# A graph layer's second pass over its edges: sigmoid by table instead of exponential and logarithm, batches of four pairs, the product on VectorE

## The chip, the cores and the metric

One core of a Trainium2 chip runs the program. The metric is device time in microseconds of one execution; the median of several executions counts.

## What is computed

Two layers over a graph of 3125 nodes and 103125 edges, 64 features, everything float32. The edges come sorted by their destination. The first layer is the one that matters here:

```python
h = relu(layernorm(x))
total = concat([h[src], h[dst], edge_attr], 1) @ W_full + b_full      # (103125, 128)
total = batch_norm(total, bn1_g, bn1_b)                               # over all edges
filter_fea, core_fea = split(total, 2, axis=1)
nbr_msg = sigmoid(filter_fea) * softplus(core_fea)                    # (103125, 64)
atom_update = segment_sum(nbr_msg, dst, 3125)
x = x + softplus(h + batch_norm(atom_update, bn2_g, bn2_b))
```

The second layer takes `h = relu(layernorm(x))` again, multiplies it by a 64x64 matrix, and sums it over the edges with weights from the degrees of the nodes.

## The kernel before

Batch norm needs the mean and variance of all totals before a single message can be made, so the first layer goes over the edges twice. The edges are cut into groups of 1024 (101 groups, the last one short), and groups into two halves of 512.

**First pass** (lines 392 to 621). Per group GpSimd gathers the rows of `h` by source with eight indirect DMAs, TensorE transposes them together with the edge features, multiplies by the weights and adds the destination's part by a one-hot product. ScalarE copies the result from PSUM (`totals`, line 553) and issues one DMA that writes the group's 128 x 1024 totals to `total_d` in DRAM, one row of 4 KB for each of the 128 output features (line 560). VectorE takes the statistics. TensorE, VectorE and ScalarE also count edges per pair of nodes for the third pass.

**Between the passes** (lines 639 to 722) VectorE turns the statistics into a scale and an offset for each feature and lays them out twice over 128 partitions: `filt` for the filter features, `core` for the core features. A flag `bounded_i` says whether the values are small enough for the plain form of the functions (it is 1 for these inputs). SyncE has by then issued the first loads of the second pass.

**Second pass** (lines 832 to 1037). Its unit is a pair of groups, 51 in all, the last of one group. Partitions 0 to 63 hold the first halves of the two groups, 64 to 127 the second halves, so a pair is two tiles of 128 x 1024: `Ft` (filter) and `Ct` (core). All engines run loops over pairs with two buffers for each tile; `pipelined` (line 75) writes such a loop, with a lag for each part.

- SyncE (`load`, `load_totals`, line 633) issues four DMAs per pair, each over 64 partitions with rows of 2 KB, once ScalarE has read the slot.
- ScalarE (`exps`, `sigmoid`, `both_logs`, lines 938 to 957) computes everything with exponential and logarithm, so that one table set serves for all. Per pair: the exponential of the filter, the exponential of the core, one logarithm of 1 + x over both (2048 columns), and of the filter's logarithm once more the exponential with a minus sign. That last result is the sigmoid.
- GpSimd (`multiply`, line 1000) makes the product `msg_t`.
- TensorE (`transposes`, line 1022) turns it to edges by features in PSUM, 8 transposes per pair.
- VectorE (`by_edge`, line 919) copies it to `msg`; `hots_fit` (line 780) builds one-hots of each edge's destination within a window of 64 nodes that begins at the group's first node; `adds_fit` (line 788) adds the finished windows to `agg`, whose place it reads from `base_i` into a register.
- TensorE (`products`, line 809) multiplies messages by one-hots, 16 products per pair, into the two window banks.

A flag `fits_i` says whether each group's nodes lie within a window; else a general form loops over all windows. Third pass: dense products with the counts (lines 1176 to 1382).

The plain form of the functions on ScalarE:

```python
nc.scalar.activation(low_f[...], Ft[...], ACT.Exp, bias=filt[:, 1:2], scale=filt[:, 0:1])
nc.scalar.activation(low_c[...], Ct[...], ACT.Exp, bias=core[:, 1:2], scale=core[:, 0:1])
nc.scalar.activation(logs[...], low[...], ACT.Ln, bias=1.0)
nc.scalar.activation(sig[...], sig[...], ACT.Exp, scale=-1.0)
```

Of the kernel before, what the change touches and what calls it, by code (L numbers as in the profile page):

```python
# [26 lines left out]
P = 128  # L27
SLOTS = 8
GROUP = P * SLOTS
HALF = GROUP // 2  # L30
WIN = 64
# [3 lines left out]
CAP = 40.0  # L35


def build_gnn(nc, x, src, dst, edge_attr, w_full, b_full, bn1_g, bn1_b, bn2_g, bn2_b, w1, b1, out):
# [81 lines left out]
    total_d = nc.dram_tensor("total_d", (D, NG * GROUP), fp32).ap()  # L120
# [3 lines left out]
    with ctx:  # L124
# [221 lines left out]
        with ExitStack() as st:  # L346
# [45 lines left out]
            with nc.Block() as block:  # L392
# [139 lines left out]
                def _(a):  # L532
                    a.sem_inc(tot_sb, LEAD)
                    for u in range(2):
                        a.sem_inc(tot_out[u], 16)
# [30 lines left out]
                    a.wait_ge(tot_out[0], 16 * (PAIRS + 2))  # L566
                    a.wait_ge(tot_out[1], 16 * (PAIRS + 1))
# [58 lines left out]
        filt, core = sb("filt", [P, 3]), sb("core", [P, 3])  # L626

        W2 = [P, 2, 2, HALF]
        pairs_of_totals = ExitStack()
        Ft, Ct = sb("Ft", W2, fp32, pairs_of_totals), sb("Ct", W2, fp32, pairs_of_totals)  # L630
        total_in = [sem(f"total_in{b}") for b in range(2)]

        def load_totals(sp, b, k, nu):
            for tile, f0 in ((Ft, 0), (Ct, F)):
                for h in range(2):
                    from_ = total_d[f0:f0 + F, ds(k * (2 * GROUP), nu * GROUP)].rearrange("f (u h e) -> f h u e", u=nu, h=2)
                    sp.dma_start(tile[h * F:(h + 1) * F, b, 0:nu, :], from_[:, h, :, :]).then_inc(total_in[b], 16)

        with ExitStack() as st:
# [3 lines left out]
            aff = sb("aff", [D, 3], fp32, st)  # L643
# [7 lines left out]
            twice = psum("twice", [P, 2, 3], st)  # L651
            gb_in, bn, rt, halved, aff_in = sem("gb_in"), sem("bn"), sem("rt"), sem("halved"), sem("aff_in")
            with nc.Block() as block:
                @block.sync
                def _(sp):
                    sp.dma_start(gb[:, 0:1], bn1_g.rearrange("(f a) -> f a", a=1)).then_inc(gb_in, 16)
                    sp.dma_start(gb[:, 1:2], bn1_b.rearrange("(f a) -> f a", a=1)).then_inc(gb_in, 16)
                    for k in range(2):
                        load_totals(sp, k, k, 2)
# [3 lines left out]
                def _(v):  # L663
# [22 lines left out]
                    step(7, nc.vector.tensor_scalar(aff[0:F, 0:2], aff[0:F, 0:2], -1.0, None, ALU.mult))  # L686
                    step(8, nc.vector.tensor_scalar(aff[:, 2:3], aff[:, 1:2], -1.0, CAP, ALU.mult, ALU.add))
# [27 lines left out]
                def _(pe):  # L715
                    pe.wait_ge(picked, 1)
                    pe.wait_ge(bn, 8)
# [6 lines left out]
        class WindowSums:  # L724
# [5 lines left out]
            def __init__(self, name, st, into, rows, places):  # L730
# [4 lines left out]
                self.rel_pair = sb(name + "_rel_pair", [P, 2, 2, SLOTS], fp32, st)  # L735
                self.ps = [psum(f"{name}_ps{u}", [rows, WIN], st) for u in range(2)]
# [36 lines left out]
            def places_fit(self, v, b, k, last):  # L773

                nu = 1 if last else 2
                nc.vector.tensor_tensor(self.rel_pair[:, b, 0:nu, :], dst_at[:, ds(2 * k, nu), :],
                                        base_bc[:, ds(2 * k, nu), 0:1].to_broadcast([P, nu, SLOTS]),
                                        ALU.subtract).then_inc(self.rel_ready, 1)

            def hots_fit(self, v, b, k, last):  # L780
                nu = 1 if last else 2
                v.wait_ge(self.summed, 2 * k + 1)
                v.wait_ge(self.rel_ready, k + 1)
                nc.vector.tensor_tensor(self.hot[:, 2 * b:2 * b + nu, :, :].rearrange("p u s w -> p (u s) w"),  # L784
                                        iota_w[:, :].unsqueeze(1).to_broadcast([P, nu * SLOTS, WIN]),
                                        self.rel_pair[:, b, 0:nu, :].rearrange("p u s -> p (u s)").unsqueeze(2).to_broadcast([P, nu * SLOTS, WIN]),
                                        ALU.is_equal).then_inc(self.hot_ready, nu)
            def adds_fit(self, v, k, last):
                nu = 1 if last else 2
                firsts = [v.value_load(base_i[0:1, ds(4 * k + 2 * u, 1)], min_val=0, max_val=N - 1) for u in range(nu)]  # L790
                for u, first in enumerate(firsts):
                    v.wait_ge(self.summed, 2 * k + u + 3)
                    v.wait_ge(self.added, 2 * k + u + 2)
                    window = self.into[0:self.rows, ds(first, WIN)]
                    nc.vector.tensor_tensor(window, window, self.ps[u][:, :], ALU.add).then_inc(self.added, 1)  # L795

# [12 lines left out]
            def products(self, pe, general, lhs, g, b, u):  # L809
# [7 lines left out]
                if general:  # L817
                    settle(pe)
                    with pe.Fori(0, NW) as r:
                        pe.wait_ge(self.hot_ready, g * NW + r + 1)  # L820
                        pe.wait_ge(self.added, g * NW + r + 2)
                        tiles(0, 0).then_inc(self.summed, 1)
                else:
                    pe.wait_ge(self.hot_ready, g + 1)
                    pe.wait_ge(self.added, g + 1)
                    tiles(u, 2 * b + u).then_inc(self.summed, 1)


# [3 lines left out]
        with ExitStack() as st:  # L832

            low = sb("low", [P, 2, 2, 2, HALF], fp32, st)
            low_f, low_c = low[:, :, 0, :, :], low[:, :, 1, :, :]
            y = sb("y", W2, fp32, st)
            logs = sb("logs", [P, 2, 2, 2, HALF], fp32, st)
            sig, soft = logs[:, :, 0, :, :], logs[:, :, 1, :, :]
            msg_t = sb("msg_t", W2, fp32, st)
            msg = sb("msg", [P, 4, SLOTS, F + 1], fp32, st)  # L840
            ps_m = [psum(f"ps_m{q}", [P, 4, P], st) for q in range(4)]
            sums = WindowSums("b", st, agg, F + 1, 4)

            low_f_r, low_c_r, y_r = sem("low_f_r"), sem("low_c_r"), sem("y_r")
            exp_f, exp_c, ln_f, ln_c = sem("exp_f"), sem("exp_c"), sem("ln_f"), sem("ln_c")
            sig_r, soft_r, msg_t_r = sem("sig_r"), sem("soft_r"), sem("msg_t_r")
            msg_ps, msg_sb, ones_set = sem("msg_ps"), sem("msg_sb"), sem("ones_set")


            def evacuated(b, u):  # L850

                return (msg[:, 2 * b + u, :, 0:F].rearrange("p (h c) f -> p c h f", h=2),
                        ps_m[2 * b + u][:, :, :].rearrange("p c (h f) -> p c h f", h=2))

            with nc.Block() as block:
                @block.sync
                def _(sp):
                    def load(wide, n, b, k, last):
                        nu = 1 if last else 2
                        if isinstance(k, int) and k < 2:  # L860
                            return
# [538 lines left out]
```

## Time and profile before

| | |
|---|---|
| median of 3 runs | 1626.9 us |
| the three runs | 1620.46, 1626.9, 1627.44 us |
| profiled execution, span from first to last instruction | 1622.5 us |
| TensorE matmul busy | 1326.1 us, 82% |
| VectorE busy | 1137.5 us, 70% |
| GpSimd busy | 946.9 us, 58% |
| ScalarE busy | 760.4 us, 47% |
| DMA | 195.94 MB, 121 GB/s in the mean |

For the profiled execution the span is the one time that is given. PE is TensorE, PEld its weight loads, DVE is VectorE, ACT is ScalarE, POOL is GpSimd, SP is SyncE; a q behind a name is that engine's instruction queue. Shares are means over the whole span, whose stages have different limits, so they are read by stage. Idle time stands in square brackets in a timeline, with what ended it.

### The profile page before, as it was taken

To read this page: it belongs to the slowest core of one execution; us is meant where nothing else is said; L and a number is where in the kernel's file an instruction comes from. 1 tells how busy PE (TensorE), PEld (TensorE's weight loads), DVE (VectorE), ACT (ScalarE), POOL (GpSimd) and SP (SyncE) were. 2 spreads that over 40 slices of the span, in tenths; PEclk is the share of its full clock that TensorE was granted. 3 is DMA by queue.
4 is the path that set the end of the run, shared out by engine and by line. 5 is a ranking of instruction groups with operands and counts; after the bars stand their busy time and mean duration, and the time that the engine had idled before them with its cause. 6 is when DMAs were issued, how large, how long until landed. Compare 5 with 4: busy or idle time off the path is not lost. (4 is left out here: it accounts for less than half of the span.)

```text
span 1622.5 us, 29405 instructions
## 1 busy us (share of the span) xinstructions
PE 1326.1 (82%) x5915; PEld 660.6 (41%) x5915; DVE 1137.5 (70%) x3261; ACT 760.4 (47%) x1071; POOL 946.9 (58%) x877
## 2 busy tenths in 40 slices
PE   1499989999999999999999989997367676740899
PEld 1333333333333333333333333332156565630566
DVE  7157767777776676777667766775488999867783
ACT  0134333344343343443344334443499999923462
POOL 5377777777777777777777777775044444420000
PEclk9999989999998999999999989998588989865798
DMA  1344545555554554555455544453388888701000
GB/s 53 84 127 129 133 115 133 128 131 133 132 132 112 132 133 128 132 133 132 115 129 133 133 126 125 124 132 97 93 208 208 211 210 209 182 3 40 3 8 11
DMA packets 253117, 195.94 MB, mean 121 GB/s; under 512 B 186342, under 2 KB 194189, under 8 KB 253091
## 3 DMA queue, kind: packets, MB, share of 16 engines
q1 hardware_dynamic: 212691, 116.15, 31.6%
q10 hardware_dynamic: 14544, 52.96, 8.3%
q0 software_dynamic: 25856, 26.53, 7.8%
q8 instruction: 11, 0.18, 0.0%
q14 instruction: 15, 0.12, 0.0%
HBM read 138.54 MB, written 56.99 MB: 121 GB/s over the span
## 5 line engine op out<-in xcount | busy, mean ns | idle before, releaser
L437 POOL DMA_INDIRECT Z<-h_tab,idx x808 | 800.1, 990 | 273.8 <-issue 259.8
L580 PE MATMUL ps_tot<-hot_t,B_win 64*128 64x512 f32 x404 | 388.2, 1092 | 0.0
L471 DVE TENSOR_SCALAR hot_key<-iota_key,key 128x800 bf16<-128x800 int16 x808 | 361.3, 447 | 0.0
L617 PE MATMUL ps_cnt<-hot_key,hot_lo 128*128 128x416 bf16 (+1 forms) x1616 | 332.5, 366 | 0.0
L617 PEld LDWEIGHTS ps_cnt<-hot_key,hot_lo 128*128 128x128 bf16 x1616 | 163.3, 106 | 301.8 <-issue 203.6
L543 ACT ACTIVATE ZT<-ps_z 128x512 f32<-128x512 f32 x202 | 110.2, 594 | 369.1 <-PE ps_z L587 369.1
L592 PE MATMUL ps_tot<-ZT,w_edge 128*128 128x512 f32 x404 | 208.7, 641 | 39.2 <-ACT ZT L543 37.2
L550 ACT ACTIVATE count<-ps_cnt 128x416 f32 (+1 forms) x404 | 183.7, 509 | 102.3 <-DVE ps_cnt L483 90.0
L470 DVE TENSOR_SCALAR hot_lo<-iota_lo,lo_f 128x128 bf16<-128x128 int16 x808 | 224.0, 277 | 2.0
L558 ACT ACTIVATE tot<-ps_tot 128x512 f32<-128x512 f32 x202 | 120.7, 598 | 214.5 <-PE ps_tot L580 214.5
L498 DVE BATCH_NORM_STATS2 stats<-tot 128x512 f32 (+1 forms) x200 | 137.7, 689 | 111.8 <-ACT tot L558 110.8
L483 DVE TENSOR_TENSOR ps_cnt<-ps_cnt,count 128x13 f32<-128x13 f32 (+1 forms) x404 | 56.6, 179 | 211.8 <-PE ps_cnt L617 107.6
L1007 POOL TENSOR_TENSOR msg_t<-logs 128x1024 f32<-128x1024 f32 (+1 forms) x51 | 119.6, 2347 | 138.0 <-ACT logs L957 138.0
L580 PEld LDWEIGHTS ps_tot<-hot_t,B_win 64*128 64x128 f32 x404 | 71.4, 196 | 218.5 <-issue 218.5
L587 PE MATMUL ps_z<-ident,Z 128*128 128x128 f32 x808 | 110.0, 281 | 48.6 <-DMA Z<-h_tab,idx 48.4
L784 DVE TENSOR_TENSOR b_hot<-iota_w,b_rel_pair 128x1024 f32<-128x1024 f32 (+1 forms) x51 | 138.8, 2722 | 3.0 <-PE b_ps L813 2.6
L813 PE MATMUL b_ps<-b_hot,msg 128*65 128x64 f32 x1616 | 120.1, 240 | 8.4 <-DVE agg L795 2.3
L1028 PE MATMUL ps_m<-ident,msg_t 128*128 128x128 f32 x404 | 57.0, 285 | 83.8 <-POOL msg_t L1007 83.5
L587 PEld LDWEIGHTS ps_z<-ident,Z 128*128 128x128 f32 x808 | 96.8, 145 | 62.2 <-issue 41.8
L813 PEld LDWEIGHTS b_ps<-b_hot,msg 128*65 128x65 f32 x1616 | 114.4, 155 | 18.6 <-issue 10.4
L592 PEld LDWEIGHTS ps_tot<-ZT,w_edge 128*128 128x128 f32 x404 | 70.9, 195 | 114.3 <-issue 113.6
L502 DVE TENSOR_SCALAR hot_t<-d_row,base_p 64x1024 f32<-64x1024 int32 x101 | 74.3, 736 | 38.0 <-DMA d_row<-in_dst 27.5
(167 smaller groups left out, 1049.8 us busy)
## 6 DMA issues: line engine op xcount, KB each, us to landing
total_d<-tot ACTq DMA_DIRECT2D x101, 512.0 KB
Z<-in_edge_attr SPq DMA_DIRECT2D x201, 128.0 KB
d_row<-in_dst SPq DMA_DIRECT2D x100, 256.0 KB, 4.1
Ft<-total_d SPq DMA_DIRECT2D x100, 256.0 KB, 3.9
Ct<-total_d SPq DMA_DIRECT2D x100, 256.0 KB, 4.6
Z<-h_tab,idx POOLq DMA_INDIRECT x808
B_win<-b_tab SPq DMA_DIRECT2D x101, 32.0 KB
idx<-in_src SPq DMA_DIRECT2D x100, 4.0 KB
```

What stands on the lines that cost most here:

```text
L437: pool.indirect_dma_start(Z[:, u, s, 0:F], None, h_tab[:, :], bass.IndirectOffsetOnAxis(ap=idx[:, u, s:s + 1], axis=0)).then_inc(gathered[ ...
L470: nc.vector.tensor_scalar(hot_lo[:, h, s, :], iota_lo[:, :], lo_f[:, u, 4 * h + s:4 * h + s + 1], None, ALU.is_equal)
L471: done = nc.vector.tensor_scalar(hot_key[:, h, s, :], iota_key[:, :], key[:, u, 1, 4 * h + s:4 * h + s + 1], None, ALU.is_equal)
L498: nc.vector.bn_stats(stats[:, 2 * g + h, :], half).then_inc(tot_bn, 1)
L550: last = nc.scalar.activation(count[:, a0:b0, ds(first, WINH)], ps_cnt[h][k][:, :, :], ACT.Copy)
L558: nc.scalar.activation(tot[:, u, h * HALF:(h + 1) * HALF], ps_tot[h][:, :], ACT.Copy).then_inc(tot_sb, 1)
L580: return nc.tensor.matmul(ps_tot[h][:, :], B_win[:, place, :], edges, start=False, stop=stop)
L587: last = nc.tensor.transpose(ps_z[h][:, s * P:(s + 1) * P], Z[:, u, 4 * h + s, :], ident[:, :])
L592: nc.tensor.matmul(ps_tot[h][:, :], w_edge[:, :], ZT[:, h, :], start=True, stop=False).then_inc(zt_used, 1)
L617: last = nc.tensor.matmul(ps_cnt[h][k][:, :, :], hot_lo[:, h, s, :], hot_key[:, h, s, a0 * WINH:b0 * WINH], start=(s == 0), stop=(s == 3))
L784: nc.vector.tensor_tensor(self.hot[:, 2 * b:2 * b + nu, :, :].rearrange("p u s w -> p (u s) w"), iota_w[:, :].unsqueeze(1).to_broadcast([P ...
L813: last = nc.tensor.matmul(self.ps[place][:, :], lhs(s), self.hot[:, hots, s, :], start=(s == 0), stop=(s == SLOTS - 1))
```

## The change

The totals are kept in DRAM as 2 x 101 x 64 x 1024, so that filter rows of two groups lie side by side and a pair is loaded by two DMAs over 128 partitions with rows of 4 KB; partitions now hold (group, feature). The first pass writes them with two DMAs per group. There are eight slots for pairs (`RING`) instead of two. ScalarE works in batches of four pairs (`BATCH`): the sigmoid table, sigmoids of four pairs in two instructions; then the table with exponential and logarithm, softplus as exponential and logarithm of 1 + x, in two instructions each. All is in place. VectorE makes the product. Windows have 40 nodes instead of 64. All relative node positions are computed once at the start. The loops over pairs are written out instead of run as loops. GpSimd has nothing to do in this pass. The form for large values and the general form change in the same manner and don't run with these inputs.

```diff
-WIN = 64
+WIN = 40
...
-    total_d = nc.dram_tensor("total_d", (D, NG * GROUP), fp32).ap()
+    total_d = nc.dram_tensor("total_d", (2, NG, F, GROUP), fp32).ap()
...
                     def totals(i, u, g, tail):
-                        a.wait_ge(tot_out[u], 16 * i + 16)
+                        a.wait_ge(tot_out[u], 32 * i + 32)
...
-                        a.dma_start(total_d[:, ds(g * GROUP, GROUP)], tot[:, u, :]).then_inc(tot_out[u], 16)
+                        for k in range(2):
+                            a.dma_start(total_d[k, ds(g, 1), :, :].rearrange("a f e -> (a f) e"), tot[k * F:(k + 1) * F, u, :]).then_inc(tot_out[u], 16)
...
+        RING = 8
+        BATCH = 4
...
+        def load_filter(sp, k):
+            sp.dma_start(Ft[0:rows_of(k), k % RING, :], total_d[0, 2 * k:min(NG, 2 * k + 2), :, :].rearrange("u f e -> (u f) e")).then_inc(filt_in[k % RING], 16)
...
-                    step(7, nc.vector.tensor_scalar(aff[0:F, 0:2], aff[0:F, 0:2], -1.0, None, ALU.mult))
-                    step(8, nc.vector.tensor_scalar(aff[:, 2:3], aff[:, 1:2], -1.0, CAP, ALU.mult, ALU.add))
...
+                        for k in range(RING, NPAIR):
+                            sp.wait_ge(turned, 2 * (k - RING) + 2)
+                            load_filter(sp, k)
+                            load_core(sp, k)
...
+                    def filters(k0, k1):
+                        a.preload_act_table_set("sigmoid_and_others")
+                        for k, n in together(k0, k1):
...
+                            nc.scalar.activation(Ft[at], Ft[at], ACT.Sigmoid, bias=filt[0:rows_of(k), 1:2], scale=filt[0:rows_of(k), 0:1]).then_inc(sig_r, n)
...
+                    def cores(k0, k1):
+                        a.preload_act_table_set("natural_log_exp_and_others")
...
+                            nc.scalar.activation(Ct[at], Ct[at], ACT.Exp, bias=core[0:rows_of(k), 1:2], scale=core[0:rows_of(k), 0:1]).then_inc(exp_r, n)
...
+                            nc.scalar.activation(Ct[at], Ct[at], ACT.Ln, bias=1.0).then_inc(soft_r, n)
...
+                    def multiply(k, wide):
+                        r = rows_of(k)
+                        v.wait_ge(sig_r, k + 1)
...
+                            v.wait_ge(soft_r, k + 1)
+                        nc.vector.tensor_tensor(Ft[0:r, k % RING, :], Ft[0:r, k % RING, :], Ct[0:r, k % RING, :], ALU.mult).then_inc(product_r, 1)
...
+                        for k in range(NPAIR + 1):
+                            if k < NPAIR:
...
+                                multiply(k, wide)
+                                if not general:
+                                    one_hots(k)
...
+                            by_edge(k - 1, general)
...
+                            elif k >= 2:
+                                add(k - 2)
...
+                    def window_sums(k):
+                        for u in range(groups_of(k)):
+                            pe.wait_ge(msg_sb, 2 * k + 2)
+                            pe.wait_ge(hot_r, k + 1)
+                            if k >= 1:
+                                pe.wait_ge(added, 2 * k + u - 1)
```

On ScalarE, in the second pass, the loop body of one pair was this (`low` holds the exponentials, `logs` their logarithms and the sigmoid):

```order
L941 ISA [waits total_in0]
L942 ACTIVATE low<-Ft,filt 128x1024 [waits ln_f]
L944 ACTIVATE low<-Ct,core 128x1024
L956 REGISTER_ALU
L957 ACTIVATE logs<-logs 128x1024 [waits ln_f]
L949 REGISTER_ALU
L952 ACTIVATE logs<-low 128x2048 [waits msg_t_r,exp_c,exp_f]
```

and four pairs are this in the changed kernel:

```order
L862 ACT_TABLE_LOAD
L867 ACTIVATE Ft<-Ft,filt 128x2048 [waits filt_in5,filt_in4]
L867 ACTIVATE Ft<-Ft,filt 128x2048 [waits filt_in7,filt_in6]
L870 ACT_TABLE_LOAD
L875 ACTIVATE Ct<-Ct,core 128x2048 [waits core_in5,core_in4]
L875 ACTIVATE Ct<-Ct,core 128x2048 [waits core_in7,core_in6]
L879 ACTIVATE Ct<-Ct 128x2048 [waits exp_r] x2
```

Four instructions for each pair have become six and two table loads for four pairs, and the wait for the product (`msg_t_r`) is gone.

On VectorE, in the same pass, one pair was this order before, shown from its start, where it isn't yet in the loop (`b_hot` are the one-hots):

```order
L776 TENSOR_TENSOR b_rel_pair<-dst_at,base_bc 128x16
L924 COPY msg<-ps_m 128x4x2x64 [waits msg_ps] x2
L784 TENSOR_TENSOR b_hot<-iota_w,b_rel_pair 128x1024 [waits b_rel_ready,b_summed]
L790 TENSOR_LOAD base_i
L790 ISA x2
L790 TENSOR_LOAD base_i
L790 ISA x2
L795 ISA [waits b_added,b_summed]
L795 TENSOR_TENSOR agg<-agg,b_ps 65x64
```

and a round is this now (the last two rows come twice, once per group):

```order
L925 TENSOR_TENSOR Ft<-Ft,Ct 128x1024 [waits soft_r,sig_r]
L941 TENSOR_TENSOR hot<-iota_w,rel 128x640 [waits summed]
L935 COPY msg<-ps_m 128x4x2x64 [waits summed,turned] x2
L948 TENSOR_LOAD base_i
L948 ISA x2
L948 TENSOR_LOAD base_i
L948 ISA x2
L954 ISA [waits added,summed]
L954 TENSOR_TENSOR agg<-agg,ps_win 65x40
```

The product stands ahead of the one-hots, the copies have moved behind them, and between the register loads and the last long instruction now stands a copy.

## Rows read from the trace of the kernel before

**Rows 1.** Stretches: busy us of PE, PEld, DVE, ACT, POOL; clock; DMA share, GB/s.

```profile
100.00:1150.00 1050.00, 986.64 (x3156) 391.97 (x3157) 725.33 (x2773) 405.92 (x793) 772.48 (x781) 0.93 0.49 126
1200.00:1400.00 200.00, 136.58 (x1599) 122.82 (x1597) 181.80 (x240) 200.00 (x160) 94.37 (x40) 0.94 0.88 209
```

**Rows 2.** Groups of instructions, 1170 to 1430 us: count, busy, mean ns, idle before.

```profile
L784 DVE TENSOR_TENSOR b_hot<-iota_w,b_rel_pair 128x1024 f32<-128x1024 f32 x50 | 138.1, 2763 | 2.9 <-PE b_ps L813 2.6
```

**Rows 3.** Timeline of one pair: start us, us, engine, line.

```profile
1283.73 1.09 PE L1028 MATMUL ps_m<-ident,msg_t 128*128 128x128 f32 x8 [1.73 <-POOL msg_t L1007]
1283.90 1.23 ACT L944 ACTIVATE low<-Ct,core 128x1024 f32<-128x1024 f32 x1
...
1284.95 2.08 PE L813 MATMUL b_ps<-b_hot,msg 128*65 128x64 f32 x32
1285.00 0.22 DVE L795 TENSOR_TENSOR agg<-agg,b_ps 65x64 f32 x1 [0.20 <-DVE agg L795]
1285.04 1.04 ACT L957 ACTIVATE logs<-logs 128x1024 f32<-128x1024 f32 x1
1285.25 0.17 DVE L776 TENSOR_TENSOR b_rel_pair<-dst_at,base_bc 128x16 f32 x1
1285.36 1.29 DVE L924 COPY msg<-ps_m 128x512 f32<-128x512 f32 x2
...
1285.98 1.89 ACT L952 ACTIVATE logs<-low 128x2048 f32<-128x2048 f32 x1
...
1287.78 1.23 ACT L942 ACTIVATE low<-Ft,filt 128x1024 f32<-128x1024 f32 x1
```

**Rows 4.** Timeline of the end of the second pass.

```profile
1425.71 3.50 PE L813 MATMUL b_ps<-b_hot,msg 128*65 128x64 f32 x32 [1.41 <-DVE agg L795]
...
1427.64 1.23 DVE L784 TENSOR_TENSOR b_hot<-iota_w,b_rel_pair 128x1024 f32<-128x1024 f32 x1 [0.23 <-PE b_ps L813]
...
1430.90 0.69 DVE L784 TENSOR_TENSOR b_hot<-iota_w,b_rel_pair 128x512 f32<-128x512 f32 x1
...
1433.99 0.22 DVE L795 TENSOR_TENSOR agg<-agg,b_ps 65x64 f32 x1 [0.99 <-PE b_ps L813]
```

**Rows 5.** Timeline of its start.

```profile
1166.31 1.28 ACT L931 ACT_TABLE_LOAD   x1 [4.96 <-PEq L653]
...
1167.61 1.24 ACT L942 ACTIVATE low<-Ft,filt 128x1024 f32<-128x1024 f32 x1
...
1177.71 1.94 PE L1028 MATMUL ps_m<-ident,msg_t 128*128 128x128 f32 x8 [12.63 <-POOL msg_t L1007]
```

**Rows 6.** Timeline of ScalarE behind the second pass, with its table loads.

```profile
1451.32 1.28 ACT L1154 ACT_TABLE_LOAD   x1
1454.29 1.54 ACT L1156 ACTIVATE T<-T 125x1600 f32<-125x1600 f32 x1 [1.69 <-DVE T L1123]
1455.86 1.54 ACT L1158 ACTIVATE T<-T 125x1600 f32<-125x1600 f32 x1
1457.41 1.28 ACT L1160 ACT_TABLE_LOAD   x1
1458.70 0.22 ACT L1160 ACTIVATE nrow<-nrow 125x25 f32<-125x25 f32 x1
```

**Rows 7.** Line 790, register loads ahead of the adds: ns min/median/max.

```profile
L790 DVEq FUSED_REGOPS  x197: 57/190/190, 1187.8 to 1433.2; - x197
L790 DVEq TENSOR_LOAD <-base_i x101: 303/306/317, 1187.5 to 1432.8; - x101
```

**Rows 8.** Stretches with reads only, columns as in rows 1.

```profile
8.00:9.00 1.00, 0.00 (x0) 0.00 (x0) 0.00 (x0) 0.00 (x0) 1.00 (x1) 1.00 0.31 125
1155.00:1160.00 5.00, 0.00 (x0) 0.00 (x0) 4.86 (x5) 0.20 (x1) 0.00 (x0) 0.50 1.00 243
```

**Rows 9.** First pass, ScalarE: groups of the page, and line 560 alone.

```profile
L543 ACT ACTIVATE ZT<-ps_z 128x512 f32<-128x512 f32 x202 | 110.2, 594 | 369.1 <-PE ps_z L587 369.1
...
L560 ACTq DMA_DIRECT2D total_d<-tot x101: 338/338/397, 85.8 to 1147.3; - x101
```

More of the change, by code:

```diff
@@ L832, in build_gnn @@
-        with ExitStack() as st:
[L834 to L853, printed above, removed]
+                settle(pe)
@@ new lines, in products, with groups_of, together, done_all @@
+                with pe.Fori(0, NW) as r:
+                    pe.wait_ge(self.hot_ready, g * NW + r + 1)
+                    pe.wait_ge(self.added, g * NW + r + 2)
+                    tiles(0, 0).then_inc(self.summed, 1)
+        with ExitStack() as st:
+            rel = sb("rel", [P, NG, SLOTS], fp32, st)
+            NHOT = 3
+            hot = sb("hot", [P, NHOT, 2, SLOTS, WIN], fp32, st)
+            msg = sb("msg", [P, 2, 2, SLOTS, F + 1], fp32, st)
+            log_c = sb("log_c", [P, GROUP], fp32, st)
+            NBANK = 4
+            ps_m = [psum(f"ps_m{q}", [P, 4, P], st) for q in range(NBANK)]
+            ps_win = [psum(f"ps_win{u}", [F + 1, WIN], st) for u in range(2)]
+            sums = WindowSums("b", st, agg, F + 1, 1, ps_win)
+            sig_r, exp_r, soft_r = sem("sig_r"), sem("exp_r"), sem("soft_r")
+            affine_r, abs_r, exp_w, log_r, log_used = sem("affine_r"), sem("abs_r"), sem("exp_w"), sem("log_r"), sem("log_used")
+            product_r, turned, msg_sb, ones_set = sem("product_r"), sem("turned"), sem("msg_sb"), sem("ones_set")
+            rel_r, hot_r, summed, added = sem("rel_r"), sem("hot_r"), sem("summed"), sem("added")
+            batches = [(k, min(NPAIR, k + BATCH)) for k in range(0, NPAIR, BATCH)]
+            def groups_of(k):
+                return min(2, NG - 2 * k)
+            def together(k0, k1):
+                k = k0
+                while k < k1:
+                    n = 2 if k + 1 < k1 and rows_of(k + 1) == P else 1
+                    yield k, n
+                    k += n
+            def done_all(k):
+                return k // RING * 16 + 16
@@ L857, in _ @@
                 def _(sp):
[L858 to L861, printed above, removed]
-                        if wide:
-                            sp.wait_ge(y_r, k + 1)
-                            sp.wait_ge(low_c_r, k + 1)
-                        else:
-                            sp.wait_ge(exp_c, k + 1)
-                            sp.wait_ge(exp_f, k + 1)
-                        settle(sp)
-                        load_totals(sp, b, k, nu)
@@ new lines, in window_sums @@
+                    def window_sums(k):
+                        for u in range(groups_of(k)):
+                            pe.wait_ge(msg_sb, 2 * k + 2)
+                            pe.wait_ge(hot_r, k + 1)
+                            if k >= 1:
+                                pe.wait_ge(added, 2 * k + u - 1)
+                            for s in range(SLOTS):
+                                last = nc.tensor.matmul(ps_win[u][:, :], msg[:, k % 2, u, s, :], hot[:, k % NHOT, u, s, :],
+                                                        start=(s == 0), stop=(s == SLOTS - 1))
+                            last.then_inc(summed, 1)
@@ new lines, in stage @@
+                    def stage(general):
+                        for k in range(NPAIR):
+                            transposes(k)
+                            if general:
+                                pe.wait_ge(msg_sb, 2 * k + 2)
+                                for u in range(groups_of(k)):
+                                    sums.products(pe, lambda s: msg[:, k % 2, u, s, :], 2 * k + u)
+                            elif k >= 1:
+                                window_sums(k - 1)
+                        if not general:
+                            window_sums(NPAIR - 1)
```

315 lines of the change are left out of this document (131 added, 184 removed).

## The prediction

> **What bounds the kernel now.** I read the execution by stage first. From 100 to 1150 us runs the first pass over the edges: TensorE is busy 987 of 1050 us and sets its pace [rows 1]. From 1167.6 to 1434.2 us runs the second pass, which the change rewrites [rows 4, 5]. In its steady part ScalarE is busy 200.00 of 200 us with 160 instructions, four to a pair, so 40 pairs at 5.00 us [rows 1]. VectorE follows closely, 182 of 200 us; the DMA share is 0.88 at 209 GB/s. So ScalarE sets the pace, and VectorE and the DMA engines would stop a large gain soon if nothing else changed. The chain of waits of the page ends in the third pass, which the change leaves as it is, and says nothing of the second.
>
> What a pair consists of stands in the timeline [rows 3]. ScalarE: an exponential of 1024 columns with scale and bias tiles takes 1.23 us, the next instruction starts 1.14 later; one of 1024 without them 1.04; the logarithm over 2048 takes 1.89 and is followed after 1.80. VectorE: two copies in 1.29 us, two adds 0.42 apart (0.20 waited and 0.22 run), 0.25 to the next instruction. The one-hots take 2.76 us in the mean [rows 2], but 1.23 when GpSimd has no product to make, at the end of the stage, and 0.69 for half the elements [rows 4]. TensorE: eight transposes in 1.09 and sixteen products in 2.08 us.
>
> **The change, part by part.** *ScalarE.* Per pair it issued four instructions over 5120 columns; now per four pairs it issues two sigmoids, two exponentials, two logarithms, each over 2048 columns, and two table loads (its order stands with the diff). The third function per element is gone, and no wait on GpSimd is left. A 2048-column instruction with scale and bias is 1.23 + (1.89 - 1.04) = 2.08 us, 1.98 from start to start [rows 3]. No row has a sigmoid; the nearest are exponential and logarithm, which differ by nothing beyond their operands, so I take the same. A table load stands behind running work at the end of the kernel: it starts when the activation ends (1455.86 + 1.54), and the next activation starts 1.29 us later [rows 6]. With the lost overlap of 0.1 that is 1.4 us per switch. Four pairs cost 4 x 1.98 + 2 x 1.80 + 2 x 1.4 = 14.3 us, 3.58 per pair. From above a switch is bounded by the other load there, from which 2.97 us pass to the next activation (1451.32 to 1454.29) [rows 6]; that one also waited for VectorE, so I take 1.4 and keep 2.97 for a rival.
>
> The Trainium skill, "ScalarE: Activation LUTs", section "What ACT_TABLE_LOAD costs", speaks against this change: each switch to another set costs the load and a drain, about 2.66 us in all. The load of 1.28 us in the trace agrees with its 1283 ns; the drain is not to be seen there. By that figure, an estimate, four pairs would cost 11.5 + 2 x 2.76 = 17.0 us, 4.26 per pair, and the stage would end some 20 us later than by my sum.
>
> *VectorE.* A round is now the product and one-hots of a pair, the copies of the pair before and the adds of the one before that. The product has moved here from GpSimd, and the register loads that stood behind a long one-hot instruction now stand behind a short copy. The product is a tensor-tensor of 1024 float32, as the undisturbed one-hots: 1.23 us, 1.14 from start to start. 640 one-hots lie between 0.69 (512) and 1.23 (1024): 0.82, less overlap 0.75. GpSimd now has no work, so the 2.76 does not return. Copies 1.20, adds and what follows 0.42 + 0.25 [rows 3]. Sum 3.76. The two register loads take 0.31 + 0.19 us each on VectorE's queue with some 0.1 around them, 1.25 in all [rows 7]. If the queue gets to them while the first copy still runs they are covered (1.2 us of copies); if only once the second starts, they add up to 0.6. In the loop of before they ran under the one-hots. I take them as covered, since copies and one-hots run back to back there, and keep 4.36 as the other end. 3.76 is above ScalarE's 3.58: **VectorE becomes the bound**. The product waits for the logarithm of a whole batch, and behind it in the queue stand copies and adds of earlier pairs; ScalarE runs 0.7 us per batch ahead, so this is only met at the start.
>
> *TensorE*: 1.09 + 2.08 = 3.17 us per pair at 2.4 GHz, a little less for 40 columns than for 64: below 3.76. The products of a pair wait for its copies and now also for the adds of the pair before, which VectorE makes right behind those copies; the next pair's transposes queue behind the products, and their copy is due only a round later, so 2.08 + 1.09 after the adds (3.2 of 3.76) is in time. At 1.2 GHz the same work took 1.94 [rows 5] + 3.50 [rows 4] = 5.44. The granted clock was 0.94 of full in the steady part [rows 1], that is 12% of the time at the lower level. A single slow pair is mostly absorbed, two in a row are not; for 12% of 200 us, 4.4 pairs by 1.7 us, less what is absorbed, I add 5 us.
>
> *Loads.* A pair is 1 MB either way, in rows of 4 KB instead of 2. With 2 KB rows all engines busy move 243 GB/s (share 1.00), 4.3 us per pair. Rows of 6.4 KB move 125 GB/s at a share of 0.31, 400 GB/s at full share [rows 8]: 2.6 us. 4 KB lies between; I take it nearer the long rows, about 3 us, hidden below 3.76. A slot is free again once its pair is transposed, two batches ahead, so latency is covered. SyncE waits once per pair for the transposes, with only later loads behind it, and issues two instead of four DMAs.
>
> *First pass.* ScalarE issues one DMA more per group, 0.34 us, 101 times. It idles 369 us there before the copies out of ps_z, 3.7 per group, waiting for TensorE [rows 9]: nothing. Were that cover gone, it would be 34 us. Two steps fewer between the passes, smaller iotas and memsets: nothing.
>
> *Sum.* First sigmoid at 1167.8 (one branch now stands ahead of the table load, two small steps are gone). Two sigmoids, a switch, two exponentials, a logarithm: 3.96 + 1.4 + 3.96 + 1.9 = 11.2, so the first product starts at 1179.0. Fifty pairs by 3.76 are 188; the first two rounds lack copies and adds, -2.5; the second batch is 1.8 us late; the last half pair and its chain of transposes, copy, products and adds some 7. End 1373.3, plus 5 for the clock, plus 1 for a longer jump over the unused variants: 1379, against 1434.2 [rows 4]. **55 us less.** The span of the profiled execution would be 1622.5 - 55 = 1567.5; that execution lies 4.4 below the median 1626.9, and carrying the difference over gives 1572.
>
> **Rivals.**
> 1. *ScalarE stays the bound, by the switches.* It decides once a switch costs over (4 x 3.76 - 11.5) / 2 = 1.8 us. At 2.97 [rows 6], four pairs take 17.5 us: first logarithm ready at 1182, the thirteenth batch 12 x 17.5 later at 1392, then three pairs and the tail, 15: 1407, so 27 us saved and 1600. The page named above, by its 2.66, gives about 6 us less, 1594. For it: switches between full-length activations have no row. Against: the row at 1457.41. Chance 0.12.
> 2. *The reads bind.* At 243 GB/s a pair takes 4.31 us: 50 x 0.55 = 27 us more than the sum, less what the ring holds in advance (8 pairs): 22, thus 1594. Against: [rows 8]. Chance 0.07.
> 3. *TensorE at 1.2 GHz throughout.* It decides from 5.0 us per pair. 5.44 by 50 is 272, end about 1458, 23 us later than before: 1650, **slower**. For it: products now wait for adds in every round. Against: TensorE's busy share rises from 0.68 to about 0.84, and 0.68 held 0.94 of the clock [rows 1]. Chance 0.05.
> 4. *It doesn't do what it says*: a window of 40 nodes must hold each group of 1024 edges, else the kernel loops over all 79 windows. In the reference's inputs the widest group spans 34 nodes, so no. 0.01, slower by far.
> 5. *The gain is eaten* by batches running in step with each other (products wait for logarithms, loads for transposes, sigmoids for loads) at near 5.0 us per pair: 1627. The 0.7 us per batch and four free slots speak against. 0.04.
> 6. Register loads exposed, 4.36 per pair: 1602, 0.06 at full size.
>
> **How the numbers follow.** The forecast with its own spread, 1555 to 1590, has 0.65. Switches, reads and register loads take the upper side to 1603. ScalarE's 3.58 without clock losses, and a median that falls among the lower of the three runs shown (1620.5), take the lower to 1553. A measurement of this kernel tells 0.5%, 8 us, from no change. Faster: all but rivals 3, 4 and 5, 0.90; same 0.04 (rival 5); slower 0.06.
>
> **What would show it.** Second pass from about 1167 to 1379 us; VectorE busy nearly throughout, one-hots near 0.82, products near 1.2 us; ScalarE idle before sigmoids, waiting for DMA, about a twentieth of the time; table loads of 1.28, the next activation 1.3 later; TensorE's clock near 0.9; DMA share near 0.75. The first pass unchanged. Wrong if VectorE idles over 10% in the steady part, or if the span outside the second pass moves by over 5 us.

## The result and the profile after

| | before | after |
|---|---|---|
| median (runs) | 1626.6 us (4) | 1556.1 us (4) |
| range of the runs | 1620.5 to 1627.4 | 1549.7 to 1560.4 |
| ratio, 95% interval | | 0.9565, 0.9531 to 0.9598 |
| span of the profiled execution | 1622.5 us | 1547.9 us |
| first table load of the second pass to the next stage's | 1166.3 to 1437.1, 270.8 us | 1160.4 to 1362.8, 202.4 us |
| before that stretch, behind it | 1166.3, 185.4 us | 1160.4, 185.1 us |

The changed kernel is faster by 70.5 us in the medians. Of the 74.6 us between the two profiled executions 68.4 lie in the second pass, 5.9 before it, 0.3 behind it. The length from table load to table load is the measure used below for every kernel: it holds the whole second pass and nothing of the first.

First the windows of the changed kernel: the first pass as in [rows 1], two stretches between the passes (the second is that of [rows 8]), and two in the second pass. The columns are the same: length, busy us of PE, PEld, DVE, ACT, POOL, clock, DMA share, GB/s.

```profile
100.00:1150.00 1050.00, 977.70 (x3156) 387.58 (x3156) 724.56 (x2765) 405.81 (x792) 768.84 (x777) 0.94 0.49 126
1152.00:1157.00 5.00, 0.98 (x4) 0.93 (x4) 3.49 (x11) 0.41 (x2) 0.00 (x0) 0.50 0.99 384
1155.00:1160.00 5.00, 1.36 (x5) 1.00 (x5) 2.20 (x15) 0.20 (x1) 0.00 (x0) 0.50 1.02 417
1200.00:1250.00 50.00, 40.90 (x555) 37.99 (x554) 46.93 (x85) 49.78 (x28) 0.00 (x0) 1.00 0.89 292
1250.00:1300.00 50.00, 40.85 (x555) 37.93 (x553) 46.71 (x84) 49.78 (x29) 0.00 (x0) 1.00 0.85 292
```

ScalarE is still full, 49.78 of 50 us, but now does 14 pairs in that time and not 10. VectorE has 46.7 to 46.9, GpSimd nothing. TensorE's clock is 1.00, where it was 0.94. The DMA engines carry 292 GB/s at a share of 0.85 to 0.89. Between the passes, where the first eight pairs are read, they carry 384 and then 417; before, 243 at 1.00 in the same 1155 to 1160 us [rows 8].

One batch on ScalarE and one round on VectorE, from the timeline (start us, us, engine, line):

```profile
1248.09 4.08 ACT L867 ACTIVATE Ft<-Ft,filt 128x2048 f32<-128x2048 f32 x2
...
1252.19 1.28 ACT L870 ACT_TABLE_LOAD   x1
1252.23 1.22 DVE L925 TENSOR_TENSOR Ft<-Ft,Ct 128x1024 f32<-128x1024 f32 x1
1253.37 0.82 DVE L941 TENSOR_TENSOR hot<-iota_w,rel 128x640 f32<-128x640 f32 x1
1253.49 4.08 ACT L875 ACTIVATE Ct<-Ct,core 128x2048 f32<-128x2048 f32 x2
...
1254.10 1.28 DVE L935 COPY msg<-ps_m 128x512 f32<-128x512 f32 x2
...
1255.30 0.18 DVE L954 TENSOR_TENSOR agg<-agg,ps_win 65x40 f32 x1
...
1255.69 0.19 DVE L954 TENSOR_TENSOR agg<-agg,ps_win 65x40 f32 x1 [0.21 <-DVE agg L954]
1255.80 1.22 DVE L925 TENSOR_TENSOR Ft<-Ft,Ct 128x1024 f32<-128x1024 f32 x1
...
1257.47 3.70 ACT L879 ACTIVATE Ct<-Ct 128x2048 f32<-128x2048 f32 x2
...
1261.19 1.28 ACT L862 ACT_TABLE_LOAD   x1
...
1262.48 2.09 ACT L867 ACTIVATE Ft<-Ft,filt 128x2048 f32<-128x2048 f32 x1
```

ScalarE's batch lasts from 1248.09 to 1262.48, 14.39 us or 3.60 per pair, with no gap; each activation begins 1.29 or 1.30 after the table load ahead of it began. VectorE's round is 1252.23 to 1255.80, 3.57: product 1.14, one-hots 0.73, copies 1.20, 0.39 to the second add, 0.11 to the next product. **The two engines are in balance**, though ScalarE sets the pace by a hair: one round per batch takes 3.67, since its product waits for the batch's logarithm, so that four rounds of VectorE (14.28 of work) take ScalarE's 14.39. The first add starts as the second copy ends, so the register loads ahead of it are covered.

The start and the end of the pass, same view:

```profile
1160.40 1.28 ACT L862 ACT_TABLE_LOAD   x1 [5.20 <-PEq L660]
...
1161.69 4.08 ACT L867 ACTIVATE Ft<-Ft,filt 128x2048 f32<-128x2048 f32 x2
...
1173.10 1.23 DVE L925 TENSOR_TENSOR Ft<-Ft,Ct 128x1024 f32<-128x1024 f32 x1 [10.66 <-ACT Ct L879]
...
1352.86 1.21 DVE L925 TENSOR_TENSOR Ft<-Ft,Ct 64x1024 f32<-64x1024 f32 x1
...
1359.57 0.19 DVE L954 TENSOR_TENSOR agg<-agg,ps_win 65x40 f32 x1 [0.99 <-PE ps_win L1004]
...
1362.84 1.28 ACT L1129 ACT_TABLE_LOAD   x1 [17.87 <-PEq L840]
```

11.4 us from the first sigmoid to the first product, fifty rounds in 179.8 (3.60 each), 6.9 from there to the end of the last add: 198.1 in all.

### The profile page after: what moved, and what is told of

Its sections match the earlier page's. It is cut to its first block and busy times, and to the rows that moved or that the text cites. A ratio compares the mean times of both kernels' runs of the same rounds, so it can differ in the third digit from the quotient of the medians.

```text
span 1547.9 us, 27866 instructions
## 1 busy us (share of the span) xinstructions
PE 1289.3 (83%) x5919; PEld 635.0 (41%) x5919; DVE 1079.8 (70%) x3262; ACT 688.0 (44%) x970; POOL 826.6 (53%) x825
## 5 line engine op out<-in xcount | busy, mean ns | idle before, releaser
L471 DVE TENSOR_SCALAR hot_key<-iota_key,key 128x800 bf16<-128x800 int16 x808 | 354.8, 439 | 0.0
L593 PE MATMUL ps_tot<-ZT,w_edge 128*128 128x512 f32 x404 | 205.0, 631 | 39.7 <-ACT ZT L543 36.2
L1004 PE MATMUL ps_win<-hot,msg 128*65 128x40 f32 x1616 | 105.8, 232 | 30.7 <-DVE agg L954 30.7
L1004 PEld LDWEIGHTS ps_win<-hot,msg 128*65 128x65 f32 x1616 | 101.5, 141 | 40.8 <-DVE msg L935 40.4
L1259 DVE CAST cnt_b<-count 128x5625 bf16<-128x5625 uint8 (+1 forms) x9 | 84.6, 9421 | 17.4 <-PE ps_l L1342 17.4
L1336 PE MATMUL ps_hm<-cnt_b,G_hm 128*128 128x375 bf16 (+1 forms) x225 | 45.8, 374 | 56.5 <-DVE G_hm L1270 56.5
```

The source lines that it names most:

```text
L471: done = nc.vector.tensor_scalar(hot_key[:, h, s, :], iota_key[:, :], key[:, u, 1, 4 * h + s:4 * h + s + 1], None, ALU.is_equal)
L593: nc.tensor.matmul(ps_tot[h][:, :], w_edge[:, :], ZT[:, h, :], start=True, stop=False).then_inc(zt_used, 1)
L1004: last = nc.tensor.matmul(ps_win[u][:, :], msg[:, k % 2, u, s, :], hot[:, k % NHOT, u, s, :], start=(s == 0), stop=(s == SLOTS - 1))
```

## The experiments

All kernels are compared with the kernel before on the same chip. Edits are to the changed kernel unless said otherwise. A pass length comes from the one profiled execution, a median from all. In e4, whose median is that of before, the pass was 4.3 us longer than in the execution shown of before (275.1 against 270.8); so differences in the pass of up to some 4 us (e3, e6, e9, e10) are not told from none.

| label | edit | median us | ratio (95%) | pass us | against 202.4 |
|---|---|---|---|---|---|
| e1_win64 | windows of 64 | 1578.9 | 0.972 (0.969, 0.976) | 222.8 | +20.4 |
| e2_extra_table_load | third table load per batch | 1572.4 | 0.969 (0.965, 0.973) | 217.8 | +15.4 |
| e3_gpsimd_product | product on GpSimd | 1560.3 | 0.963 (0.959, 0.968) | 206.2 | +3.8 |
| e4_layout_only | before, with new layout in DRAM | 1624.6 | 1.000 (0.998, 1.002) | 275.1 | |
| e5_loads_of_64_partitions | loads cut by partitions | 1598.5 | 0.985 (0.982, 0.987) | 234.9 | +32.5 |
| e6_rows_of_2kb | loads cut by columns | 1559.1 | 0.960 (0.957, 0.963) | 203.9 | +1.5 |
| e7_four_slots | `RING = 4` | 1732.6 | 1.066 (1.063, 1.069) | 386.9 | +184.5 |
| e9_combined | one table load per batch, adds between copies, windows of 36 | 1553.4 | 0.957 (0.954, 0.961) | 200.8 | -1.6 |
| e10_alternate_order | one table load per batch | 1557.5 | 0.959 (0.956, 0.962) | 201.1 | -1.3 |
| e11_cores_first | e9 with core loads issued earlier | 1546.3 | 0.952 (0.950, 0.954) | 192.4 | -10.0 |

**VectorE as a bound (e1).**

```diff
-WIN = 40
+WIN = 64
```

> The changed kernel with windows of 64 nodes again. If VectorE and ScalarE are as near to each other as the trace says (3.57 and 3.60 us per pair), one-hots of 1024 elements (1.22 us for 0.82) put VectorE at 3.97 and the pass grows by 50 x 0.37 = 18 us, to about 1575. If VectorE had slack and ScalarE alone set the pace, nothing would change: 1556.

Groups of lines, 1200 to 1300 us:

```profile
L941 DVE TENSOR_TENSOR hot<-iota_w,rel 128x1024 f32<-128x1024 f32 x25 | 30.4, 1215 | 0.0
```

The pass grew by 20.4 us, 0.41 per pair, where 18 were expected. One-hots over 1024 elements take 1.22 instead of 0.82 us, and VectorE's work is added in full: what was balance has become a clear bound. VectorE waits for no product's inputs any more, and ScalarE waits (12.2 us of 130) before its sigmoids for slots to be loaded.

**What a switch costs (e2).**

```diff
                     def filters(k0, k1):
+                        a.preload_act_table_set("exp_and_others")
                         a.preload_act_table_set("sigmoid_and_others")
```

> The changed kernel with one table load more per batch of four pairs (a third set ahead of the sigmoid's), 13 in all. If a switch costs what the row shows, 1.3 us, ScalarE goes from 14.4 to 15.7 us per batch: 13 x 1.3 = 17 us more, 1573. If a switch costs 2.66 us, 35 us more: 1591. If VectorE alone bound the pass with slack on ScalarE, less than 10 us more.

ScalarE's timeline at a batch's start:

```profile
1243.39 1.28 ACT L862 ACT_TABLE_LOAD   x1
1244.68 1.28 ACT L863 ACT_TABLE_LOAD   x1
1245.97 4.08 ACT L868 ACTIVATE Ft<-Ft,filt 128x2048 f32<-128x2048 f32 x2
1250.07 1.28 ACT L871 ACT_TABLE_LOAD   x1
1251.37 4.08 ACT L876 ACTIVATE Ct<-Ct,core 128x2048 f32<-128x2048 f32 x2
```

Every load takes 1.29 from start to start, and 13 more of them cost 15.4 us, 1.2 each. So ScalarE has no slack of note against VectorE, which here waits for logarithms 6.2 of 130 us, and a switch costs its 1.28 us and no more. The Trainium skill, "ScalarE: Activation LUTs", section "What ACT_TABLE_LOAD costs", has a drain on top, 2.66 us together; by that, an estimate, 13 loads would have cost 35 us. The measurement decides: no drain here.

**Where the product is made (e3).** The line of the product and its waits move from VectorE's block to GpSimd's.

```diff
+                @block.gpsimd
+                def _(pool):
...
+                        nc.gpsimd.tensor_tensor(Ft[0:r, k % RING, :], Ft[0:r, k % RING, :], Ct[0:r, k % RING, :], ALU.mult).then_inc(product_r, 1)
```

> The changed kernel with the product back on GpSimd, all else as changed. VectorE's own work falls from 3.57 to 2.43 us per pair. If GpSimd's product blocks VectorE's one-hots as it seemed to before (1.5 us per pair more), VectorE is at about 3.97 and the time is near 1575. If it does not, ScalarE stays at 3.60 and the time is 1556 or a little more for the longer chain.

The pass is 3.8 us longer, which alone could be spread, and the interval of the ratio (0.959 to 0.968) overlaps that of the changed kernel (0.953 to 0.960). Of the two expectations, 1575 is out and "1556 or a little more" (1560) holds. Groups of lines, 1200 to 1300 us: count, busy and mean ns, idle before; then three one-hots of one batch, with GpSimd's four products in one row, from the timeline.

```profile
L913 POOL TENSOR_TENSOR Ft<-Ft,Ct 128x1024 f32<-128x1024 f32 x27 | 70.6, 2648 | 30.4 <-ACT Ct L879 30.4
L949 DVE TENSOR_TENSOR hot<-iota_w,rel 128x640 f32<-128x640 f32 x26 | 41.0, 1576 | 0.2 <-issue 0.2
L867 ACT ACTIVATE Ft<-Ft,filt 128x2048 f32<-128x2048 f32 x14 | 28.9, 2092 | 4.3 <-DMA Ft<-total_d 4.2
```

```profile
1232.70 0.81 DVE L949 TENSOR_TENSOR hot<-iota_w,rel 128x640 f32<-128x640 f32 x1
1232.73 11.14 POOL L913 TENSOR_TENSOR Ft<-Ft,Ct 128x1024 f32<-128x1024 f32 x4 [3.89 <-ACT Ct L879]
...
1235.47 0.94 DVE L949 TENSOR_TENSOR hot<-iota_w,rel 128x640 f32<-128x640 f32 x1
...
1239.01 2.64 DVE L949 TENSOR_TENSOR hot<-iota_w,rel 128x640 f32<-128x640 f32 x1
```

The one-hots take 1.58 us in the mean, twice their 0.82. Beside GpSimd's products they take anything from 0.94 to 2.78. VectorE saves 1.14 per pair and pays 0.76 back, and is then busy 78.5 of 100 us. It is a slowdown of the kind that [rows 2] show against [rows 4]. ScalarE sets the pace either way, so the move of the product is worth little by itself once the third function is gone. ScalarE's 4.3 us of waiting for loads would make up most of the 3.8; that a slower product holds the slots longer is argued, not shown.

**The writes of the first pass (e4).** The kernel before, with only the new layout of `total_d`, its two writes per group and the loads' addresses:

```diff
-                        a.dma_start(total_d[:, ds(g * GROUP, GROUP)], tot[:, u, :]).then_inc(tot_out[u], 16)
+                        for k in range(2):
+                            a.dma_start(total_d[k, ds(g, 1), :, :].rearrange("a f e -> (a f) e"), tot[k * F:(k + 1) * F, u, :]).then_inc(tot_out[u], 16)
```

> The kernel before with only the new layout of the totals in DRAM and two writes per group instead of one; loads still of 64 partitions in rows of 2 KB, second pass as before. If the 6 us that the first pass was shorter in the changed kernel's trace are TensorE's clock, this is the same as before within 3 us: 1626. If they come from the writes, it is 6 us faster: 1620. If the second DMA per group on ScalarE costs, up to 34 us slower.

Nothing in the whole, 1.0001, with an interval of 0.2% or 3.5 us to either side. The aggregation that ends the first pass began at 1147.3 us, 5.7 earlier than in the execution shown of before (1152.9). It began at 1146.8 in the changed kernel, 1146.3 in e1 and 1151.4 in e2, whose first passes are the same (and at 1151.9 and 1151.1 in e10 and e11). So 5 to 6 us there vary from one execution to the next, and the 5.9 us before the second pass are no effect of the change.

**Why the reads are faster (e5, e6).** Both kernels issue two DMAs of 256 KB where the changed kernel issues one of 512. e5 cuts by partitions and keeps rows of 4 KB; e6 cuts by columns, keeps 128 partitions and has rows of 2 KB. Shown for `Ft`; `Ct` likewise, and the semaphores' values are doubled.

```diff
+            r = rows_of(k) // 2
+            for h in range(2):
+                from_ = total_d[0, 2 * k:min(NG, 2 * k + 2), :, :].rearrange("u f e -> (u f) e")
+                sp.dma_start(Ft[h * r:(h + 1) * r, k % RING, :], from_[h * r:(h + 1) * r, :]).then_inc(filt_in[k % RING], 16)
```

```diff
+            for h in range(2):
+                from_ = total_d[0, 2 * k:min(NG, 2 * k + 2), :, :].rearrange("u f e -> (u f) e")
+                sp.dma_start(Ft[0:rows_of(k), k % RING, h * HALF:(h + 1) * HALF], from_[:, h * HALF:(h + 1) * HALF]).then_inc(filt_in[k % RING], 16)
```

> The changed kernel with each load cut in two of 64 partitions, rows still of 4 KB. If the length of the rows is what makes the loads fast enough, this is as the changed kernel: 1556, DMA share about 0.87 for 292 GB/s. If the 128 partitions of one DMA matter, the share rises to 1 and the pass grows by up to 35 us: 1591.

> The changed kernel with each load cut in two by columns, 128 partitions with rows of 2 KB. If rows of 2 KB move no more than the 243 GB/s of before at full share, a pair takes 4.31 us instead of 3.60: up to 35 us more, less the 8 pairs held in advance, so about 1586, with the DMA share at 1. If the length of rows doesn't matter, 1556.

Windows of e5, then of e6, columns as above:

```profile
1152.00:1157.00 5.00, 0.00 (x0) 0.00 (x0) 4.72 (x10) 0.41 (x2) 0.00 (x0) 0.50 1.02 228
...
1200.00:1300.00 100.00, 85.63 (x921) 81.71 (x920) 77.76 (x139) 80.08 (x45) 0.00 (x0) 0.78 1.04 242
```

```profile
1152.00:1157.00 5.00, 0.90 (x4) 0.93 (x4) 3.68 (x10) 0.41 (x2) 0.00 (x0) 0.50 0.97 323
...
1200.00:1300.00 100.00, 82.36 (x1115) 76.82 (x1113) 92.46 (x164) 98.19 (x56) 0.00 (x0) 1.00 0.86 288
```

Over 64 partitions the engines are full at 242 GB/s, as in the kernel before (243), though the rows are twice as long; over 128 they carry 288 at 0.86 with the old short rows. **It is the partitions of one DMA, and not the row length**; both kernels issue the same number of DMAs, of the same size. In e5 the reads are the bound: ScalarE waits for them before its sigmoids and the batch shown takes 17.65 us,

```profile
1242.13 2.09 ACT L873 ACTIVATE Ft<-Ft,filt 128x2048 f32<-128x2048 f32 x1 [3.77 <-DMA Ft<-total_d]
...
1259.78 2.09 ACT L873 ACTIVATE Ft<-Ft,filt 128x2048 f32<-128x2048 f32 x1 [3.14 <-DMA Ft<-total_d]
```

that is 4.41 per pair, near the 4.3 that 1 MB takes at 242 GB/s. So without this part of the change nearly half of the pass's gain, 32.5 of 68.4 us, would not have come. The median lost 42 us, not 32.5: the other 10 lie mostly ahead of the pass, where SyncE now issues 32 DMAs instead of 16 before the second pass can begin, and ScalarE sits idle 13.8 us instead of 5.2 (e6 has 9.8 there):

```profile
1164.08 5.07 SPq L650 DMA_DIRECT2D Ct<-total_d  x8
...
1170.42 1.28 ACT L868 ACT_TABLE_LOAD   x1 [13.82 <-PEq L666]
```

The expectation of 1591 had left that out. The Trainium skill, "SBUF — State Buffer", section "Door 1: The DMA port swizzle (why `[64,N]` ≈ `[32,N]`)", says that 64 partitions from 0 or from 64 reach only half of the memory's ports for DMA, and its section "Can I just issue two DMAs to hit both halves?", that issuing them together helps by only 6%. The traces agree in so far as both halves are in flight in e5 and the sum stays at 242; what one half alone would reach, and the ports themselves, no run here shows. The page's own reading for 64 partitions, 196 GB/s for one transfer of 1 MiB, is lower.

**How deep the ring must be (e7).**

```diff
-        RING = 8
+        RING = 4
```

> The changed kernel with four slots instead of eight, so that a batch's loads wait for the transposes of the batch just before it. By the durations of the trace: first pair pair freed 5.9 us after the first logarithms, loaded 4.5 later, second two pairs loaded at 17.3, sigmoid 2, switch 1.3, exponentials 4, logarithm 1.9: 26.5 us per batch instead of 14.4, so 12 x 12 = 145 us more, about 1700, slower than before. If depth of buffering doesn't matter, 1556.

Slower than before, by 6.6%. The waits, 1200 to 1330 us (us in total, times, longest):

```profile
DVE Ft L925 <- ACT Ct L879: 71.1, 5, 15.4
...
ACT Ft L867 <- DMA Ft<-total_d: 59.5, 8, 9.7
```

With slots for one batch only, a batch's loads, functions and products follow each other, some 30 us per batch (28 to 31; 26.5 were expected, and 1700 for the time): the state that rival 5 feared needs only half the slots. The clock fell with it, to 0.64.

**What lies beyond balance (e9, e10, e11).** If both engines bind, both must be relieved. e10 relieves ScalarE alone: every second batch does its softplus first, so that each batch has one table load. e9 adds to this that each add stands behind a copy instead of behind the other add, and windows of 36.

```diff
-                        for k0, k1 in batches:
-                            filters(k0, k1)
+                        for n, (k0, k1) in enumerate(batches):
...
+                            parts = [partial(filters, k0, k1, n % 2 == 0 and (n == 0)), partial(cores, k0, k1, n % 2 == 0)]
+                            if n % 2:
+                                parts = [partial(cores, k0, k1, False), partial(filters, k0, k1, True)]
```

> An attempt at a faster one: every other batch does cores first and sigmoids last, so that there is one table load per batch (ScalarE 13.1 us per batch, 3.27 per pair); each of the two adds stands behind a copy, so that the second doesn't wait for the first (0.2 us less), and windows have 36 nodes (0.07 less): VectorE 3.30 instead of 3.57. If these two engines are the bound, the pass shrinks by 50 x 0.3 = 15 us, to 1541. If the reads bind (a pair per 3.3 us is 318 GB/s, and 292 took a share of 0.87, so 336 at most) or TensorE does (3.13), less than 8 us is gained: 1548 to 1556.

> The changed kernel; only the order on ScalarE differs: every second batch does its softplus first, so that one table load per batch is left instead of two (13 loads gone). ScalarE falls from 14.4 to about 13.1 us per batch, 3.28 per pair; VectorE stays at 3.57 per pair. Theory (both engines are in balance, VectorE is the bound as soon as ScalarE is quicker, the one round per batch that waits 0.1 us for the logarithm goes away): the second pass shortens by no more than 1 to 2 us. If loads for the softplus, which the SyncE queue brings only after the sigmoids' ones, come too late, it stays or grows by up to 5 us. Rival (ScalarE alone is the bound): 13 x 1.3 = 17 us shorter.

e10: 1.3 us, as expected. VectorE waits for no product's inputs there, while ScalarE waits 12.2 of 130 us for loads; so ScalarE is not the bound alone, and once it is relieved VectorE is. e9: 1.6 where 15 were hoped for. The rounds that VectorE could make without waiting took 3.2 us, but ScalarE waited 13.4 of 130 us for core features, and VectorE for ScalarE. The waits of e10, then of e9, 1200 to 1330 us, and one of them in e9's timeline:

```profile
ACT Ct L877 <- DMA Ct<-total_d: 12.2, 5, 3.5
```

```profile
ACT Ct L877 <- DMA Ct<-total_d: 13.4, 6, 4.6
DVE Ft L931 <- ACT Ft L868: 8.8, 4, 3.9
```

```profile
1254.87 2.09 ACT L877 ACTIVATE Ct<-Ct,core 128x2048 f32<-128x2048 f32 x1
1260.71 2.10 ACT L877 ACTIVATE Ct<-Ct,core 128x2048 f32<-128x2048 f32 x1 [3.75 <-DMA Ct<-total_d]
```

The DMA share there was 0.87, so the suspicion is not the rate of the reads but when they were issued. e11 tests it and issues the core load of a pair as soon as the product frees its slot, ahead of the filter load:

```diff
+                            sp.wait_ge(product_r, k - RING + 1)
+                            load_core(sp, k)
                             sp.wait_ge(turned, 2 * (k - RING) + 2)
                             load_filter(sp, k)
-                            load_core(sp, k)
```

> The kernel of e9_combined (one table load per batch, adds between the copies, windows of 36 nodes), in which ScalarE waited 13.4 us of 130 for loads of the core features. Here the core load of a pair is issued as soon as VectorE has made the product that frees its slot, ahead of the filter load, which still waits for the transposes. Theory (e9 lost its gain to the time from a slot's release to the landing of its next load): the waits shrink by more than half, 3.2 to 3.4 us per pair, second pass 165 to 180 us less start and end, that is 185 to 195 instead of 200.8, time about 1540 to 1548. Rival (the DMA engines are the bound at 3.3 us and more per pair whatever the order): the pass stays within 3 us of 200.8 with a DMA share over 0.95.

The pass falls to 192.4 us and the time to 1546.3. Its interval (0.9502 to 0.9536) and that of the changed kernel (0.9531 to 0.9598) just touch, but no time of e11 (1544.0 to 1548.6) reaches the lowest of the changed kernel (1549.7), and the 10 us in the pass are beyond its spread. Its waits, 1200 to 1330 us:

```profile
ACT Ft L869 <- DMA Ft<-total_d: 7.5, 4, 4.2
DVE Ft L932 <- ACT Ct L882: 4.5, 4, 1.6
```

Waiting for loads fell from 13.4 to 7.5 us and moved to the filter features: less by 44%, where over half was expected. What bounds e11 now was not tested; the depth of the ring and the time from issue to landing are the candidates.

## Why the prediction was right, and where it was off

The sign, the place and the mechanism were right: 55 us were forecast from the second pass and 68.4 came, with nothing else changed. From the first sigmoid to the end of the last add the terms of the sum give 211.5 us; it took 198.1. The 13.4 us between are 7.5 in the rounds, 5 for the clock and 1 for the jump, less 0.1 in start and end together.

- **VectorE, 3.76 per pair.** Mis-sized: it is 3.57. What follows the last add was taken from the old loop as 0.25 and is 0.11 in code without a loop; the adds took 0.39 and not 0.42, the one-hots 0.73 and not 0.75. Fifty rounds: 9.5 us, of which 1.2 return as the 0.1 that one round per batch waits for its logarithm, and 0.8 more at the start. Product, copies and covered register loads came as forecast, so rival 6 is out; e1 shows VectorE's cost added in full. **"VectorE becomes the bound" did not come true**: with 3.57 it lies 1% under ScalarE's 3.60, ScalarE never idles, and VectorE waits for it once per batch. e2 shows that ScalarE's cost counts almost in full as well.
- **The clock, +5 us.** It did not come. TensorE was granted 1.00 (2.4 GHz throughout) from 1200 to 1350 us with a busy share of 0.82 in the matmul rows; the 0.94 of before had been carried over. In the first rounds the clock was at 0.50, but there VectorE waited for the second batch's logarithm anyway. Why the steady part kept the high level is open. From 1200 to 1300 us e3, e5 and e7 had 0.85, 0.78 and 0.65, with single waits of 2.6 us and longer on TensorE; but e2 had 0.89 with no wait over 1.03 us, and there the transposes of a pair go from 1.09 to 1.95 us behind two waits no longer than that. Rival 3 didn't occur.

```profile
1274.32 1.09 PE L995 MATMUL ps_m<-ident,Ft 128*128 128x128 f32 x8 [0.78 <-DVE Ft L926]
1276.44 3.23 PE L1005 MATMUL ps_win<-hot,msg 128*65 128x40 f32 x32 [1.03 <-DVE agg L955]
1279.46 1.95 PE L995 MATMUL ps_m<-ident,Ft 128*128 128x128 f32 x8
```

- **ScalarE, 14.3 per batch.** 14.39 measured. The sigmoid costs what the exponential costs. The switch at 1.4, taken from the end of the program against the page's 2.66, was right; rival 1 is out by e2.
- **Loads, about 3 us per pair.** The size was right: 292 GB/s at 0.87 is 336 at full share, 3.1 us (the stretch between the passes reached 417, 2.5 us; why the two differ is open). The reason given, row length, was wrong; e5 and e6 show that it is partitions per DMA. That the size came out is luck: the sum never priced the step from 64 to 128 partitions, and over 64 even rows of 4 KB move only 242 GB/s (e5). Rows of 6.4 KB [rows 8] were those of `X`, loaded over 125 partitions, so both properties differed there and I picked the wrong one. The share of 0.75 forecast was 0.87, since pairs came faster and a pair takes 3.1 us of the engines and not 2.8. Rival 2 is what the kernel would have been with loads over 64 partitions: it forecast 22 us more than rounds of 3.76 and 1594 in all; e5 measured 32.5 more than rounds of 3.60, and 1598.5.
- **First pass, 0.** Right by e4, within its 3.5 us. The span outside the second pass did move by 6.2 us, over the 5 at which I had called myself wrong; that limit was less than what executions of one first pass differ by.
- **Start, end, jump.** 11.4 for 11.2, 6.9 for 7; the jump over unused variants, put at 1, is not to be seen: from the last add to the next stage's table load 3.1 us pass, and 2.9 did before.
- **ScalarE idle a twentieth of the time before sigmoids.** Not so, 0.2 of 50 us: that was the share by which VectorE would have been slower.
- **Rival 5** did not occur with eight slots, and occurs in full with four (e7).

In the medians 15.9 us separate 1572 and 1556.1; 13.4 are these terms, and the rest lies within the spread of the runs.

The costs that e1, e3, e5 and e7 show for single parts don't add up to the gain, since each part only keeps another bound away. No run takes out the sigmoid's table, the written-out loops or the positions computed once; what these are worth is read from rows and not shown by an experiment.

## What to carry to other kernels

When a change relieves the engine that binds, sum each engine's round from rows and look at the runner-up and at the reads: here the second was within 1% of the first, so halving the table loads alone (e10) brought next to nothing, and the DMA layout carried nearly half the gain without showing as a wait anywhere. Before explaining a transfer rate by one property, find two rows that differ only in that property. And take the loop's small leftovers from straight-line code if the new code has no loop.

## What the runs showed of the hardware

- Reads by DMAs over 64 partitions fill the DMA engines at 228 to 257 GB/s by the stretch, both halves in flight and rows of 2 or 4 KB alike. Reads by DMAs over 128 run at 288 to 292 GB/s in the pass, with share to spare. Between the passes they reach 384 and then 417 GB/s with rows of 4 KB, 323 and then 393 with rows of 2 KB (e6).
- A table load between activations of 2048 columns costs 1.29 us from start to start, also when two follow each other.
- VectorE's one-hots of 640 float32 take 0.82 us alone and up to 2.78 beside a GpSimd product over float32 tiles.
- TensorE's clock can fall to its lower level behind waits of no more than 1.03 us (e2), and stay at the higher one with waits as long (the changed kernel, 1190 to 1350 us).
